# A recommendation tower on one core: features in two fp32r parts, the pair products in one fp32r pass with both triangles added, eleven one-hot tables, dense layers in fp32

## The chip, the cores and the metric

The kernel runs on one NeuronCore of a Trainium2 chip. The metric is the device time of one execution in microseconds; the time of a kernel is the median of its runs. Everything is fp32 in memory. TensorE (PE) can also take operands as fp32r, a reduced form of the same 32 bits, and this kernel uses it where it first splits a number into a high part and the remainder, so that two or three products of parts stand for one exact product.

## The reference

```python
e = stack([tbl_f[ids[:, f]] for f in range(27)], axis=1)        # [2048, 27, 128]; tables of 1000, 1250, 12500 or 125000 rows
x = einsum('bfd,bgd->bfg', e, e).reshape(B, 27 * 27)[:, TRIL]   # 351 pairs g < f of each example
h = concatenate([bottom, x, bottom], axis=1)                    # bottom: [2048, 128]; h: [2048, 607]
h = maximum(h @ W_top1 + b_top1, 0)                             # 607 x 512
h = maximum(h @ W_top2 + b_top2, 0)                             # 512 x 256
y = h @ W_top3                                                  # 256 x 1
```

The first and the last 128 rows of W_top1 meet the same input, so both kernels add them once.

## The kernel before, in words

The 2048 examples are worked through in eight halves of 256 examples (HALF), each of two tiles of 128 (TILE). Half 0 (FIRST) and half 1 are written out, halves 2 to 6 are a hardware loop, half 7 (LAST) is written out and has a layout and an ending of its own. All engines run their own program and meet at semaphores. A half has these stages.

**Features.** embT holds the 27 features of each example as columns, with the 128 components on the partitions. Ten of the thirteen tables of 1000 rows are looked up by a product: they stay in SBUF in a high and a low fp32r part (table, split once by ACT at L534 and DVE at L414), DVE makes one-hot columns from the ids (make_hot, L420 to L441: two instructions of 125x512 for a part, four parts for a unit of two tables), and PE multiplies (onehot_unit, L739: 32 matmuls of 256 columns for a unit, both parts added into one PSUM bank). ACT copies a unit's bank to embT (emb_hot, L553). The other 17 features are gathered by POOL, one indirect DMA for a feature and a tile of 128 examples (gather, L399), 34 for a half. PE transposes them, four features to a bank (transpose_tile, L751), and ACT copies the bank to embT (emb_tile, L560). The order is the list plan: hot 0, hot 1, tile 0's bank 0, hot 2, its bank 1, and so on; tile 1's banks come between the steps of layer 1 (LAYER1_STEPS, L242). POOL gathers for half i + 1 a bank of slots as soon as PE has transposed the same bank of half i (L395).

**Pair products.** Four examples make a group. One fp32 matmul multiplies the group's 107 columns with their 104 columns that can be second in a pair (pair_products, L772), 64 groups in a half. The profile counts each fp32 matmul as two records. A unit is eight groups in two PSUM banks; ps_gram has two such pairs of banks, so PE can be two units ahead. DVE copies one bank of a unit and ACT the other (L453, L572). SP writes the four diagonal blocks of the groups to DRAM (write_gram, L319) and reads the 351 pairs back as rows, in 29 DMAs whose runs are 128 bytes (read_pairs, L327). ACT and DVE split the pairs into a high and a low part (L586, L414).

**Dense layers,** one half behind. Layer 1 is done as three fp32r matmuls for each product (split_product, L780): 48 of 256 columns in a half. Layer 2 (L808) and layer 3 (L816) are fp32. Layer 1 of half i - 1 runs between the two tiles of half i, layer 2 and 3 between the units of the second tile.

**SP** issues its DMAs in one order (half, L338): ids for later units, write_gram, ids, the 29 reads, ids, the bottom input, ids, the write of the first tile, the store of y.

**LAST** keeps 32 columns for an example (embT_end), copies its products to gram_end, turns them with PE transposes instead of a trip to DRAM (relayout, pack_pieces, pairs_back), and then runs its own layers alone.

Of the kernel before, what the change touches and what calls it, by code (L numbers as in the profile page):

```python
# [6 lines left out]
ONEHOT_TABLES = 10  # L7
# [49 lines left out]
def dlrm_tower(nc, bottom, ids, ids_onehot, tables, w_bottom_a, w_pairs, w_bottom_b, b1, w2, b2, w3, scratch, out):  # L57
# [10 lines left out]
    TQ = (NG + FQ - 1) // FQ  # L68
    RAWS = 5
    units = [tuple(range(q, min(q + 2, NO))) for q in range(0, NO, 2)]  # L70
    VS = 2
    parts = [(n, v0) for n in range(len(units)) for v0 in range(0, VB, VS)]
    ID_SLOTS = 3
    HOT_SLOTS = 5
    assert len(units) == 5 and len(parts) % HOT_SLOTS == 0 and TQ == 5 and VP <= 128

    plan = ([("hot", 0), ("hot", 1), ("tile", 0, 0), ("hot", 2), ("tile", 0, 1), ("hot", 3), ("tile", 0, 2), ("hot", 4),
             ("tile", 0, 3), ("tile", 0, 4)] + [("tile", 1, u) for u in range(TQ)])  # L80
    BUILDS = len(plan)
    BUILD_BANKS, GRAM_BANKS = 2, 4


    banks = [use[1] % BUILD_BANKS if use[0] == "hot" else
             BUILD_BANKS + use[2] % GRAM_BANKS if use[1] == 0 else (use[2] + len(units)) % BUILD_BANKS for use in plan]

    def bank_slots(u):

        return range(u * FQ, min((u + 1) * FQ, NG))  # L90

    def nth(*use):
        return plan.index(use)

    HOTS = len(parts)
    HOTS_INSIDE = HOTS - len(units)
# [7 lines left out]
    def inside_before(a):  # L104

        return len([b for b in range(a) if not ends_unit(b)])

    GB = 8
    GU = TILE // GROUP // GB
    GRAMS = 2 * GU  # L110
    GC = GROUP * PG
    JT = TILE // GROUP
    GM = GROUP * FEATURES - 1
# [6 lines left out]
    CHUNK_READS = [len([r for r in reads if r[1] == c]) for c in range(3)]  # L120


# [14 lines left out]
    with ctx:  # L137
# [8 lines left out]
        KIB = 1024  # L146
        arena_at = (nc.sbuf_base + 31) // 32 * 32
        arena = sb("arena", [128, 20 * KIB // 4], fp32)

        weight_arena_at = (nc.sbuf_base + 31) // 32 * 32  # L150
        weight_arena = sb("weight_arena", [128, 14 * KIB // 4], fp32)
# [4 lines left out]
        def in_weight_arena(name, shape, dt, at):  # L156
            return nc.alloc_sbuf_tensor_at(name, shape, dt, offset=weight_arena_at + at)

        raw = in_arena("raw", [128, RAWS, VB * D], fp32, 0)
        gram = in_arena("gram", [GM, GROUP, PG, JT], fp32, 0)  # L160
        gram_end = in_arena("gram_end", [GR, PG, J], fp32, 0)
# [14 lines left out]
        def emb(i):  # L176

            return embT_end if is_half(i, LAST) else embT
# [762 lines left out]
```

## Time and profile before

| | us |
|---|---|
| median of 3 runs | 604.71 |
| the runs | 604.71, 605.19, 601.14 |
| the profiled execution | 607.47 |
| its span, first to last instruction | 605.6 |
| PE busy in the span | 445.4 (74%) |
| POOL busy | 274.3 (45%) |
| DVE busy | 202.0 (33%) |
| ACT busy | 158.1 (26%) |

The profile is one execution, with the time of each instruction. An engine's busy time is the time in which at least one of its instructions runs; PEld is the loading of weights into PE, which overlaps the matmuls. Waits, branches and the issue of DMAs are not busy time. The 1.9 us between the span and the execution's own time lie around the span. The mean granted clock of PE over the span was 0.845 of full speed. "Remote" as a releaser means that the trace shows nobody who ended the wait.

### The profile page before, as it was taken

The numbers are of one execution on the slowest core, as the hardware profiler recorded it, in microseconds if no ns is written. First come the engines' busy times: TensorE is split into PE (matmuls) and PEld (weight loads), VectorE is DVE, ScalarE is ACT, GpSimd is POOL, SyncE is SP. The second block draws the span as 40 slices with busy tenths as digits, with TensorE's granted clock in tenths as the row PEclk, the third lists the DMA queues.
The fourth block names the chain that finished last, engine by engine and source line by source line (L and its number), as shares of the span: only waits on it lengthen the run. The fifth ranks groups of instructions, "written<-read, shape, count | busy, mean of one in ns | idle before, by whom it ended". The sixth has DMA issues, their size and how long they took to land.

```text
span 605.6 us, 8875 instructions
## 1 busy us (share of the span) xinstructions
PE 445.4 (74%) x3158; PEld 408.8 (67%) x3158; DVE 202.0 (33%) x493; ACT 158.1 (26%) x305; POOL 274.3 (45%) x279
## 2 busy tenths in 40 slices
PE   0667166987499575977769866794957948599997
PEld 0666065977289564977649766494946948489986
DVE  3780022742046111543027220271304702056221
ACT  2342031324022231213212222122312314022533
POOL 6777647365705564073732637325470364600000
PEclk9988578889779795996859978598877969689999
DMA  6997213342213321255213642045220452212000
GB/s 156 227 240 167 52 49 73 69 102 67 52 41 80 97 63 35 53 95 77 63 26 72 90 77 52 22 80 93 74 53 17 86 116 53 52 40 43 10 1 1
DMA packets 49791, 44.19 MB, mean 73 GB/s; under 512 B 30310, under 2 KB 42094, under 8 KB 49768
## 3 DMA queue, kind: packets, MB, share of 16 engines
q1 hardware_dynamic: 39440, 24.26, 21.3%
q0 software_dynamic: 8704, 17.84, 11.4%
q10 hardware_dynamic: 1623, 1.79, 1.2%
q8 instruction: 13, 0.21, 0.1%
q14 instruction: 11, 0.08, 0.0%
HBM read 39.01 MB, written 4.85 MB: 72 GB/s over the span
## 4 chain that ended last, share of the span: by engine, by line
PE 63%; another core or an unknown queue 18%; issue 11%; ACT 4%; DMA 2%; DVE 1%; SPq 1%; ACTq 0%
PE ps_build L739 24%; PE ps_gram L772 17%; PE ps_dense L780 7%; PE ps_dense L808 6%; PE ps_gram L768 2%; ACT embT L560 2%; PE ps_build L751 2%; DMA raw<-tbl_dram 2%; PE ps_gram L751 1%; PE ps_dense L816 1%; PE ps_gram L780 1%; PE ps_build L808 1%; ACT gram L572 0%; ACT embT L553 0%
## 5 line engine op out<-in xcount | busy, mean ns | idle before, releaser
L399 POOL DMA_INDIRECT rows<-tbl_dram,idx x272 | 273.6, 1006 | 253.1 <-PE ps_gram L751 108.0
L772 PE MATMUL ps_gram<-embT 128*107 128x104 f32 x896 | 126.5, 302 | 99.2 <-ACT embT L560 42.1
L739 PE MATMUL ps_build<-hot,table 125*128 125x256 f32 x1280 | 175.4, 296 | 32.0 <-DVE table L414 16.7
L772 PEld LDWEIGHTS ps_gram<-embT 128*107 128x107 f32 x896 | 116.3, 213 | 110.6 <-issue 56.9
L739 PEld LDWEIGHTS ps_build<-hot,table 125*128 125x128 f32 x1280 | 166.0, 202 | 36.3 <-issue 36.1
L453 DVE COPY gram<-ps_gram 107x416 f32<-107x416 f32 x56 | 33.0, 590 | 291.0 <-remote 186.2
L439 DVE TENSOR_SCALAR hot<-id_raw 125x512 fp32r<-125x512 f32 x320 | 119.9, 433 | 23.4 <-PE ps_build L739 11.1
L572 ACT COPY gram<-ps_gram 107x416 f32<-107x416 f32 x56 | 28.3, 507 | 171.4 <-remote 82.4
L553 ACT COPY embT<-ps_build 128x512 f32<-128x512 f32 x40 | 32.2, 805 | 139.9 <-remote 56.8
L808 PE MATMUL ps_dense<-h,w2s 128*128 128x256 f32 x112 | 45.0, 544 | 22.8 <-issue 11.8
L808 PEld LDWEIGHTS ps_dense<-h,w2s 128*128 128x128 f32 x112 | 28.7, 274 | 36.4 <-issue 20.2
L780 PE MATMUL ps_dense<-pairT,w1p 120*128 120x256 f32 (+1 forms) x252 | 35.7, 287 | 0.5 <-DVE pairT L414 0.5
L780 PEld LDWEIGHTS ps_dense<-pairT,w1p 120*128 120x128 f32 (+1 forms) x252 | 33.0, 194 | 1.2 <-DVE pairT L414 0.7
L592 ACT ACTIVATE h<-ps_dense,b1s 128x256 f32<-128x256 f32 x28 | 13.3, 475 | 61.0 <-remote 37.6
L560 ACT COPY embT<-ps_gram 128x512 f32<-128x512 f32 (+1 forms) x40 | 23.5, 615 | 3.2 <-remote 2.7
L560 ACT COPY embT<-ps_build 128x512 f32<-128x512 f32 (+1 forms) x40 | 22.5, 606 | 6.8 <-remote 3.9
L429 DVE TENSOR_SCALAR id_raw<-id_raw,vocab 125x512 f32<-125x512 int32 x40 | 19.3, 481 | 7.9 <-DMA id_raw<-ids_onehot_dram 7.9
L751 PE MATMUL ps_build<-ident,rows 128*128 128x128 f32 x136 | 20.7, 291 | 0.0
L751 PE MATMUL ps_gram<-ident,rows 128*128 128x128 f32 x136 | 20.3, 273 | 0.3 <-issue 0.3
L780 PE MATMUL ps_dense<-botT,w1b 128*128 128x256 f32 x84 | 17.5, 314 | 0.8 <-issue 0.8
L534 ACT CAST table<-raw 125x1024 fp32r<-125x1024 f32 x10 | 10.5, 1049 | 27.5 <-DMA raw<-tbl_dram 23.0
L751 PEld LDWEIGHTS ps_build<-ident,rows 128*128 128x128 f32 x136 | 16.8, 151 | 0.8 <-issue 0.7
(60 smaller groups left out, 170.3 us busy)
## 6 DMA issues: line engine op xcount, KB each, us to landing
id_raw<-ids_onehot_dram SPq DMA_DIRECT2D x40, 256.0 KB
gram_dram<-gram SPq DMA_DIRECT2D x56, 84.5 KB
raw<-tbl_dram SPq DMA_DIRECT2D x10, 448.0 KB
rows<-tbl_dram,idx POOLq DMA_INDIRECT x272
bot<-bottom_dram SPq DMA_DIRECT2D x8, 128.0 KB
w1p_raw<-w_pairs_dram ACTq DMA_DIRECT2D x1, 720.0 KB
raw<-tbl_dram SPq DMA_DIRECT2D x10, 52.0 KB
w2s<-w_dram ACTq DMA_DIRECT2D x1, 512.0 KB
```

The source lines that it names most:

```text
L399: nc.gpsimd.indirect_dma_start(rows[:, t, s * D:(s + 1) * D], None, tables[f], bass.IndirectOffsetOnAxis(idx[:, 2 * i + t, f:f + 1], 0)).t ...
L429: nc.vector.tensor_scalar(shifted, id_raw[0:VP, n % ID_SLOTS, 0:w, :], vocab[0:VP, 0:1], None, ALU.subtract).then_inc(id_shifted, 1)
L439: last = nc.vector.tensor_scalar(hot[0:VP, a % HOT_SLOTS, v, 0:w, :], shifted, float(v0 + v), None, ALU.is_equal)
L453: nc.vector.tensor_copy(*gram_bank(u, 0)).then_inc(gram_dve, 1)
L553: nc.scalar.copy(emb(i)[:, :, f:f + n], src).then_inc(emb_done, 1)
L560: nc.scalar.copy(emb(i)[:, t * TILE:(t + 1) * TILE, u * FQ:u * FQ + n], src).then_inc(emb_done, 1)
L572: nc.scalar.copy(*gram_bank(u, 1)).then_inc(gram_act, 1)
L739: last = nc.tensor.matmul(bank[:, q * HALF:(q + 1) * HALF], table[0:VP, units[n][q], bits, row:row + D], hot[0:VP, a % HOT_SLOTS, v, q, :] ...
L751: last = nc.tensor.transpose(bank[:, f * 128:(f + 1) * 128], rows[:, t, s * D:(s + 1) * D], ident[:, :])
L772: last = nc.tensor.matmul(ps_gram[u % 2][0:GM, c:c + GC], embT[:, at:at + GROUP, :].rearrange("p k g -> p (k g)")[:, 0:GM], embT[:, at:at ...
L780: last = nc.tensor.matmul(bank, w(a), x(b), start=(first and m == 0), stop=(end and m == 2))
L808: last = nc.tensor.matmul(bank[:, 0:HALF], w2s[:, c, cols], h1[:, c, :], start=(c == 0), stop=(c == M1 - 1))
```

## The change

**Features.** emb holds two fp32r planes, high and low. For a one-hot unit PE writes the products of the table's high part and those of its low part to separate halves of the bank (a unit now takes two banks, ps_wide), and ACT copies both planes in one instruction of 128x1024. For a gathered bank ACT writes the high plane (emb_tile), and DVE then subtracts it from the bank to get the low plane (tile_low). An eleventh table goes by one-hot, as a unit of one table; 16 features are gathered, 32 DMAs in a half. The slots of one-hot columns go from five to four.

**Pair products.** One fp32r matmul for a group: the stationary operand is the group's 108 high columns, the moving operand 128 columns of the high plane and 128 of the low one (256 columns; 108 of each are used). A unit is four groups in two banks, 16 units in a half, still two units deep. ACT copies the high part times 0.5 to gram, then DVE adds the low part (empty_gram), and only then is the unit's PSUM free. Each pair's value is the sum of the two triangles, so both are read back: 29 DMAs for the lower triangle and 29 for the upper. SP issues the 29 lower and 6 of the upper, ACT the other 23, right after the copies of the first two one-hot units. DVE adds the two (add_pairs), three instructions.

**Dense layers.** Layer 1 is one fp32 matmul for each product, 16 in a half, and nothing is split there. Its steps move in between the units of the first tile.

**LAST** keeps its products in fp32 with 32 columns for an example; the one-hot parts are added in PSUM there.

```diff
-ONEHOT_TABLES = 10
+ONEHOT_TABLES = 11
-    HOT_SLOTS = 5
+    HOT_SLOTS = 4
...
+            def tile_low(i, t, u):
+                dve.wait_ge(emb_done, BUILDS * i + nth("tile", t, u) + 1)
+                src = tile_bank(t, u).rearrange("p (f b) -> p b f", f=FQ)
+                at = (slice(t * TILE, (t + 1) * TILE), slice(u * FQ, (u + 1) * FQ))
+                low_part(emb[:, LOW, at[0], at[1]], src, emb[:, HIGH, at[0], at[1]]).then_inc(emb_low, 1)
+            def empty_gram(i, v):
+                dve.wait_ge(gram_act, GRAMS * i + v + 1)
+                nc.vector.tensor_tensor(gram_home(v), gram_home(v), gram_part(v, LOW), ALU.add).then_inc(gram_dve, 1)
...
+            def features(i):
                 for a in range(HOT_SLOTS, HOTS):
                     make_hot(i, a)
+                    if not is_half(i, LAST) and a % UNIT_PARTS == UNIT_PARTS - 1 and a >= 3 * UNIT_PARTS - 1:
+                        tile_low(i, 0, a // UNIT_PARTS - 2)
+            def grams(i, dense=None):
                 for u in range(GU):
+                    empty_gram(i, u)
+                    if dense is not None and 1 <= u < 4:
+                        add_pairs(dense, u - 1)
+                    if u in (4, 5):
+                        tile_low(i, 1, u - 4)
+                tile_low(i, 1, 2)
+                make_hot(i + 1, 0)
+                make_hot(i + 1, 1)
+                tile_low(i, 1, 3)
                 for u in range(GU):
+                    empty_gram(i, GU + u)
+                    if u in (2, 5):
+                        make_hot(i + 1, 2 + u // 4)
```

On ACT and PE:

```diff
+            def read_uppers(i, c):
+                if c == 0:
+                    act.wait_ge(gram_out, TILE_OUT * 2 * (i + 1))
+                    act.sem_inc(reads_begun, 1)
+                for n, rc, p, a, b in reads:
+                    if rc == c:
+                        act.dma_start(upper[p:p + b - a, c, :]...).then_inc(pairs_in[c], 16)
+            def empty_gram(i, v):
...
+                act.wait_ge(grammed, GRAMS * i + v + 1)
+                nc.scalar.activation(gram_home(v), gram_part(v, HIGH), ACT.Copy, scale=0.5).then_inc(gram_act, 1)
...
                     if use[0] == "hot":
                         emb_hot(i, use[1])
+                        if use[1] < 2:
+                            read_uppers(dense, use[1])
...
+            def pair_products(i, v):
+                if v % GU == 0:
+                    features_ready(i, v // GU)
+                if v >= 2:
+                    pe.wait_ge(gram_dve, GRAMS * i + v - 1)
+                for g in range(GB):
+                    at = (v * GB + g) * GC
+                    wide = emb_flat[:, :, at - window(v):at - window(v) + GW]
+                    last = nc.tensor.matmul(gram_at(v)[0:GM, g * 2 * GW:(g + 1) * 2 * GW]...,
+                                            emb_flat[:, HIGH, at:at + GC], wide, ...)
...
+            def grams(i, dense=None):
+                transpose_tile(i, 1, 0)
                 for u in range(GU):
+                    pair_products(i, u)
+                    if dense is not None and u < 2:
+                        layer1_bottom(dense, u)
+                    if u == 2:
+                        transpose_tile(i, 1, 1)
+                    if dense is not None and u in (3, 4):
+                        layer1_pairs(dense, u - 3)
+                    if dense is not None and u == 5:
+                        layer1_bottom(dense, 2)
+                        layer1_pairs(dense, 2)
+                    if u == 6:
+                        transpose_tile(i, 1, 2)
+                transpose_tile(i, 1, 3)
+                if dense is not None:
+                    layer1_bottom(dense, 3)
+                    layer1_pairs(dense, 3)
                 for u in range(GU):
+                    pair_products(i, GU + u)
+                    if dense is not None and u < 4:
+                        layer2(dense, u // 2, range(u % 2 * 2, u % 2 * 2 + 2))
+                    if dense is not None and u == 4:
+                        layer3(dense)
```

PE's waits before a transposed bank change too: from the third bank of a tile on it waits until ACT and DVE have taken the bank two before (emb_done, emb_low), the first two banks of tile 1 wait for ACT's copy of hot 4, and the first two of tile 0 for all of DVE's additions of the half before. A one-hot unit waits for ACT's copy of the unit two before. SP's order for a half becomes: ids, write_gram, ids, the lower reads of chunk 0 (15 DMAs), ids, chunk 1 (8), ids, chunk 2 lower and upper (6 each), ids, ids, the first tile's write, the bottom input, the store.

## Rows read from the trace of the kernel before

**Rows 1.** The profile page's chain that ended last, by line of the kernel.
```profile
PE ps_build L739 24%; PE ps_gram L772 17%; PE ps_dense L780 7%; PE ps_dense L808 6%; PE ps_gram L768 2%; ACT embT L560 2%; PE ps_build L751 2%; DMA raw<-tbl_dram 2%; PE ps_gram L751 1%; PE ps_dense L816 1%; PE ps_gram L780 1%; PE ps_build L808 1%; ACT gram L572 0%; ACT embT L553 0%
```
**Rows 2.** Stretches by half: us; busy us of PE, PEld, DVE, ACT, POOL; clock; DMA share, GB/s.
```profile
0.00:94.90 94.90, 45.81 (x323) 42.65 (x323) 36.28 (x71) 23.72 (x32) 66.48 (x68) 0.84 0.63 144
94.90:175.00 80.10, 61.38 (x392) 53.27 (x392) 27.60 (x64) 20.09 (x37) 42.40 (x42) 0.83 0.29 66
...
247.60:320.20 72.60, 55.40 (x394) 51.17 (x392) 22.84 (x59) 17.89 (x34) 33.01 (x34) 0.81 0.34 65
...
539.10:605.60 66.50, 61.78 (x499) 58.33 (x497) 24.19 (x75) 25.57 (x66) 0.00 (x0) 1.00 0.10 22
```
**Rows 3.** Timeline of PE, half 3: start us, us, engine, line [idle before <-releaser].
```profile
247.61 7.91 PE L739 MATMUL ps_build<-hot,table 125*128 125x256 f32 x64
...
276.65 8.97 PE L772 MATMUL ps_gram<-embT 128*107 128x104 f32 x64 [7.26 <-ACT embT L560]
...
285.83 1.25 PE L780 MATMUL ps_dense<-pairT,w1p 120*128 120x256 f32 x9
...
307.58 0.33 PE L772 MATMUL ps_gram<-embT 128*107 128x104 f32 x1 [1.07 <-issue]
...
318.62 1.75 PE L772 MATMUL ps_gram<-embT 128*107 128x104 f32 x16
```
**Rows 4.** Timeline of POOL, half 3: its gathers, one row each.
```profile
256.76 1.16 POOL L399 DMA_INDIRECT rows<-tbl_dram,idx  x1 [21.15 <-PE ps_gram L751]
...
275.86 0.95 POOL L399 DMA_INDIRECT rows<-tbl_dram,idx  x1 [2.97 <-remote]
...
288.32 0.94 POOL L399 DMA_INDIRECT rows<-tbl_dram,idx  x1 [6.35 <-PE ps_build L751]
...
308.34 0.95 POOL L399 DMA_INDIRECT rows<-tbl_dram,idx  x1 [0.31 <-issue]
```
**Rows 5.** Timeline of ACT, half 3: copies that started late.
```profile
251.72 0.81 ACT L553 COPY embT<-ps_build 128x512 f32<-128x512 f32 x1 [3.34 <-PE ps_build L739]
...
275.02 0.77 ACT L553 COPY embT<-ps_build 128x512 f32<-128x512 f32 x1 [8.31 <-remote]
...
301.23 0.47 ACT L592 ACTIVATE h<-ps_dense,b1s 128x256 f32<-128x256 f32 x1 [6.20 <-remote]
```
**Rows 6.** Timeline of the first half: POOL's last gather, ACT behind it.
```profile
73.14 0.94 POOL L399 DMA_INDIRECT rows<-tbl_dram,idx  x1 [0.30 <-issue]
...
77.92 0.92 ACT L572 COPY gram<-ps_gram 107x416 f32<-107x416 f32 x2 [18.48 <-remote]
```
**Rows 7.** A stretch of the first half, between gathers; columns as in rows 2.
```profile
60.00:65.00 5.00, 0.56 (x6) 0.31 (x4) 0.00 (x0) 0.00 (x0) 3.78 (x5) 0.55 0.20 51
```
**Rows 8.** The page's DMA queues: packets, MB, share of 16 engines.
```profile
q8 instruction: 13, 0.21, 0.1%
```
**Rows 9.** Timeline of SP's DMA queue, half 3: gram write and pair reads.
```profile
248.67 1.57 SPq L325 DMA_DIRECT2D gram_dram<-gram  x4
...
254.74 12.03 SPq L335 DMA_DIRECT2D pairX<-gram_dram  x29
```
**Rows 10.** The page's costliest groups: busy us, mean ns | idle before, releaser.
```profile
L453 DVE COPY gram<-ps_gram 107x416 f32<-107x416 f32 x56 | 33.0, 590 | 291.0 <-remote 186.2
L439 DVE TENSOR_SCALAR hot<-id_raw 125x512 fp32r<-125x512 f32 x320 | 119.9, 433 | 23.4 <-PE ps_build L739 11.1
L572 ACT COPY gram<-ps_gram 107x416 f32<-107x416 f32 x56 | 28.3, 507 | 171.4 <-remote 82.4
...
L560 ACT COPY embT<-ps_gram 128x512 f32<-128x512 f32 (+1 forms) x40 | 23.5, 615 | 3.2 <-remote 2.7
...
L751 PE MATMUL ps_build<-ident,rows 128*128 128x128 f32 x136 | 20.7, 291 | 0.0
```
**Rows 11.** All groups by line: the remainders of pairs, on DVE.
```profile
L414 DVE TENSOR_TENSOR pairT<-pairX,pairT 120x256 fp32r<-120x256 f32 (+1 forms) x21 | 8.9, 424 | 24.3 <-ACT pairT L586 14.4 <-issue 9.9
```
**Rows 12.** Timeline of PE, end of the last half: layer 2 in fp32.
```profile
598.56 3.62 PE L808 MATMUL ps_build<-h,w2s 128*128 128x256 f32 x16
```

More of the change, by code:

```diff
@@ L119, in dlrm_tower @@
     reads = pair_reads()
-    CHUNK_READS = [len([r for r in reads if r[1] == c]) for c in range(3)]
+    CHUNK_READS = [2 * len([r for r in reads if r[1] == c]) for c in range(3)]
     DENSE = M1 + M2 + 1
@@ L498, in _, with half @@
+            def half(i):
+                features(i)
+                grams(i, i - 1)
             dve.wait_ge(consts_made, 1)
@@ L505, in _ @@
                     split_table(q)
-            for n in range(GRAMS):
-                empty_gram(FIRST, n // GU, n % GU)
-                if n >= GRAMS - HOT_SLOTS:
-                    make_hot(1, n - GRAMS + HOT_SLOTS)
+                if n >= 2:
+                    tile_low(FIRST, 0, n - 2)
+            grams(FIRST)
             half(1)
@@ L512, in _ @@
                 half(i)
-            half(LAST, False)
-            bottom_low(LAST)
+            dve.wait_ge(grammed, GRAMS * LAST)
+            nc.vector.memset(emb_end[:, :, FEATURES:PAD], 0.0).then_inc(pad_set, 1)
+            features(LAST)
+            for u in range(EU):
+                empty_end(0, u)
+                if u < 3:
+                    add_pairs(LAST - 1, u)
+            for u in range(EU):
+                empty_end(1, u)
             for u in range(0, RG, 2):
@@ L676, in _ @@
                 half(i, i - 1)
-            half(LAST, LAST - 1)
-            bottom_high(LAST)
+            features(LAST, LAST - 1)
+            emb_tile(LAST, 1, 0)
+            for u in range(EU):
+                empty_end(0, u)
+                if u == 1:
+                    emb_tile(LAST, 1, 1)
+            layer1(LAST - 1, 0)
+            emb_tile(LAST, 1, 2)
+            layer1(LAST - 1, 1)
+            emb_tile(LAST, 1, 3)
+            layer1(LAST - 1, 2)
+            layer1(LAST - 1, 3)
+            for u in range(EU):
+                empty_end(1, u)
+                if u < M2:
+                    layer2(LAST - 1, u)
+                if u == M2:
+                    layer3(LAST - 1)
             for u in range(1, RG, 2):
@@ L726, in onehot_unit @@
             def onehot_unit(i, n):
-                s = nth("hot", n)
-                bank = build_bank(i, s)
+                if n >= 2:
+                    pe.wait_ge(emb_done, BUILDS * i + nth("hot", n - 2) + 1)
+                if n == 1 and not is_half(i, FIRST):
+                    pe.wait_ge(gram_dve, GRAMS * i)
+                banks = hot_banks(n)
                 for a in parts_of(n):
@@ L777, in split_product, with features_ready @@
-            def split_product(bank, w, x, first=False, end=False):
-                for m, (a, b) in enumerate(((HIGH, HIGH), (HIGH, LOW), (LOW, HIGH))):
-                    last = nc.tensor.matmul(bank, w(a), x(b), start=(first and m == 0), stop=(end and m == 2))
-                return last
+            def features_ready(i, t):
+                pe.wait_ge(emb_done, BUILDS * i + (BUILDS - TQ if t == 0 else BUILDS))
+                if not is_half(i, LAST):
+                    pe.wait_ge(emb_low, TILES * i + TQ * (t + 1))
@@ L883, in _ @@
                 half(i, i - 1)
-            half(LAST, LAST - 1)
+            features(LAST)
+            end_grams(LAST - 1)
             relayout()
```

507 lines of the change are left out of this document (241 added, 266 removed).

## The prediction

> **What bounds the kernel now.** I read the chain of waits first. By line it is mostly PE: the one-hot products have 24% of the span and the pair products 17% of it [rows 1]. That says PE, but PE is only 74% busy, so I cut the span into halves. A steady half takes 72.6 us, of which PE is busy 55.4; the other 17.2 us are waits. Half 0 takes 94.9, half 1 80.1 and the last 66.5, and in the last, where POOL gathers nothing, PE waits for only 4.7 us [rows 2]. So there are two bounds in a half: PE's work, and something that holds everybody up while POOL is at work.
>
> The timelines of half 3 show what. One-hot and transposes go through without a hole from 247.61, then PE waits 7.26 us for ACT and starts the pair products at 276.65. Later single fp32 records come more than a microsecond apart with "issue" before them [rows 3]. ACT's copy of the last one-hot bank starts at 275.02 after 8.31 us that nobody is shown to end, and its last layer-1 step at 301.23 after 6.20 us of the same kind [rows 5]. Beside it stands POOL: its gathers run from 256.76 with hardly a hole, POOL itself has a hole of 2.97 us before 275.86, and the next burst is 288.32 to 309.3 [rows 4]. ACT's late start is at the end of the first burst, PE's slow stretch ends some 3 us behind the second. Half 0 shows it at its plainest: gathers run on until 74.08, ACT has nothing between 59.4 and 77.92 [rows 6], while the DMA engines are only 0.20 busy [rows 7]. So I read: in the course of a burst of gathers longer than some 8 to 10 us the other engines' hand-offs get slow, and all is normal again 1 to 4 us after it. What the mechanism is I can't see. In short bursts (five gathers from 275.86) PE does its 64 records in 8.97 us, near its rate.
>
> **PE's work, part by part** (steady half). An fp32r matmul of 256 columns takes 7.91 / 64 = 0.124 us. An fp32 matmul of the pair products is two records, so 1.75 / 8 = 0.22 us, and 8.97 / 32 = 0.28 where the clock is half for a part [rows 3]. An fp32 matmul of 256 columns takes 3.62 / 8 = 0.45 us [rows 12].
> Pair products: 64 x 0.22 to 0.28 = 14.0 to 17.9 us go, 64 x 0.124 = 7.9 come: -6.1 to -10.0. This price is for 256 moving columns with 108 stationary ones, a shape that the trace lacks; the nearest rows are the one-hot product at 0.124 and layer 1 at 1.25 / 9 = 0.139, which bound it (+1.0 us at the upper).
> Eleventh table: 16 x 0.124 = +2.0. Two transposes less: 2 x 0.15 = -0.3 [rows 10].
> Layer 1: 48 x 0.124 = 5.95 go, 16 x 0.45 = 7.2 come: +1.3. It is dearer in fp32, and the gain is on DVE and ACT, which lose the splits (three of 0.42 us on DVE [rows 11], the like on ACT), but DVE keeps three additions of that length.
> Sum on PE: -3.1 to -7.0. PE's own saving is thus small, and the rest hangs on how the new hand-offs fit.
>
> **The stage of features, 31 us.** ACT's queue is what changes. Times from the start of the half. SP's write of gram takes 1.57 us to issue and the reads began 7.1 us into the half (247.6 to 254.74); the 29 reads took 12.03, so 0.41 each [rows 9]. I let gram_out come at 6. ACT: hot 0's copy, now of 1024 elements, costs 0.81 [rows 5] at 512 and, with a fixed part of 0.2, 1.4 us (bounds 0.81 and 1.6). Then 15 issues x 0.41 = 6.2 end at 12.2; hot 1 at 13.6; 8 issues x 0.41 = 3.3 end at 16.9; only now the copy of the first gathered bank (0.62 [rows 10]), 17.6, which before was done 5 us earlier. DVE stands behind it in order: tile_low (0.7, between 0.42 for 256 elements [rows 11] and 0.8) ends at 18.4, and unit 3's one-hot columns come only after that, with the shift of the ids before them. PE, which would start hot 3 at 12.5 (three units of 3.97 and two banks of 0.3 behind them), starts it at 19.6 and ends it at 23.5. Behind: unit 4's columns at 23.9, hot 4 until 27.8, the last bank, hot 5 until 30.1, ACT's copies until 31. Before it was 29.0, from 247.61 to 276.65, with the 7.26 of waiting. So this stage gets some 2 us longer, but the gathers of tile 0 break up: eight from 8.5 to 18.5, then none until the third bank's transposes at about 24, so that the stall at the end of the stage has less to live on.
> The issue on ACT is 23 x 0.41 = 9.4 us; at nothing the stage would take 25, and that is one end. The other, 34, has the transfers late as well. DVE's sum stays below: 36 x 0.375 = 13.5 for columns, five shifts, four remainders, 19 us of 31.
>
> **The stage of products and layers, 27.5 us without hold-ups.** A unit is now four matmuls (0.5 us), ACT's copy (0.51 for 416 elements, so 0.53 for 432), DVE's addition from PSUM (0.59 for the copy of 416; the addition 0.65, bounds 0.59 and 0.8) [rows 10], and three hand-offs with the matmul's drain, 0.4 in all. Two units are in flight, so a unit costs (0.5 + 0.53 + 0.65 + 0.4) / 2 = 1.04 us against 0.5 of PE's work: 16 units 16.6 us instead of 8. DVE and ACT set this, and PE fills its holes with layers. Tile 0: eight units, three banks of transposes and layer 1 are 4 + 1.8 + 7.2 = 13 us on PE, and the first step waits for add_pairs, so 14. Then PE needs tile_low of the last bank, which stands behind 2 us of make_hot and another remainder on DVE: 3 us of nothing late there. Tile 1: four units with half a layer-2 step of 0.9 each, 1.4 x 4 = 5.6, layer 3 1.5, three units at 1.04, 10.5 in all. 14 + 3 + 10.5 = 27.5. Before it was 320.15 - 276.65 = 43.5.
>
> **Hold-ups.** Without them a half is 31 + 27.5 = 58.5. Gathers of a half are now 32 x 1.25 = 40 us. From the transposes of tile 0's third bank (24) on they run nearly without a break: four, four, then those of tile 1's first bank until 39; and again eight after the banks at the middle, 10 us. The hand-offs of the pair products lie in just these two. Before, the two bursts cost 7 [rows 3] and about 10 us. I take 3 for each, 6 in all, since each burst is 10 to 15 us and not 16 to 21 [rows 4]: a half of 64 to 65. The ends are 0 and the 10 of the second burst twice, 20.
>
> **The sum, in the time of the profiled execution.** Half 0: 94.9 + 4 = 99, an estimate: its unit of 16 x 0.124 = 2.0 and as much again for the transfer and the splits of the eleventh table; the products there wait for the end of the gathers as before. Half 1: 80.1 less the same 8 as in the loop, less the weights' splits, plus a queue behind half 0's gathers = 70. Five at 64 = 320. The last: 66.5 + 9 for features (31 against 22) + 1.3 x 2 for the two layer 1 = 78. Sum 567, and with the 1.9 outside the span 569. The profiled execution (607.47) is 0.46% above the median of the runs (604.71), so 566 for the median; the rivals are brought to the median in the same way.
>
> **Rivals.**
> Free run: gather bursts of 10 us cost nothing. For it: five gathers in a row cost nothing. Against it: the third burst part is 15 us. 97 + 64.5 + 5 x 58.5 + 78 = 532 in span, 531 at the median.
> Long hold-up: each of the two bursts takes 5 us, half 68.5: 99 + 74.5 + 342.5 + 78 = 594, so 593.
> Crawl, the one on the other side: the products now need three hand-offs for four groups, where before a bank of four went to one engine and back, and hand-offs are just what gets slow. In half 0 before, ACT copied no unit for 18.48 us [rows 6]. If nothing is made in the 15 us after tile 0's last gathers and three more go in features, a half is 31 + 27.5 + 17.5 = 76: 102 + 78 + 380 + 78 = 638, so 637. It decides from hold-ups of 12 us a half: 605.6 = 99 + 6h + 6 + 78 gives h = 70.4. Against it: the supply of gathers ends when PE stands still, since POOL waits for the transposes.
> Instruction fetch: the 17.2 us are holes in the supply of instructions and follow their number. PE's records go from 390 to 324 in a half, ACT's and SP's DMAs up: 58.5 + 17.2 x 324 / 390 = 72.8, and 99 + 79 + 364 + 78 = 620, so 619. Against it: this queue moved 13 packets in all [rows 8], and the stalls come in each half and end with POOL's bursts.
> The Trainium skill's page Runtime: NRT & Kernel Launch, section Instruction fetch mechanics, says that instructions come in blocks of 256 through a DMA queue of the engine's own and that a taken branch outside the window stalls. By that rule the loop would pay at each turn, and the time would be the 619 of this rival; the 13 packets in a span with five turns speak against it.
>
> **Chances.** Main 0.45, free run 0.20, long hold-up 0.12, crawl 0.16, fetch 0.05, and 0.02 for no change by chance. A measurement of this kernel tells about 1%. Faster by over 1%: 0.45 + 0.20 + 0.08 = 0.73; within 1% 0.07, with the upper part of the long hold-up; slower 0.20. The time is that of the main case, 566; its own range is 548 to 585. The range is 530 to 615: it takes the free run and the long hold-up in and leaves most of the crawl out.
>
> **What would show it.** Halves of 64 us by the starts of the first one-hot product; features 31 us with hot 3 late behind ACT's issues; fp32r pair products in 0.5 us for four; ACT and DVE alternating with PE at 1.04 us a unit; 58 reads; layer 1 in 1.8 us a step. It is wrong if one-hot unit 3 starts on time, if a unit of products takes over 1.5 us outside of gather bursts, or if the holes lie where POOL rests.

## The result and the profile after

| | before | after |
|---|---|---|
| median of 22 runs | 605.02 us | 613.49 us |
| lowest and highest | 600.05 to 612.66 | 605.80 to 652.09 |
| the profiled execution after | | 608.59, span 606.8 |

The ratio of after to before is 1.011, with a 95% interval of 1.007 to 1.014, so the changed kernel is about 1% slower; I had forecast 566 us. The ratio is taken over the undisturbed runs of both kernels, in which the changed kernel takes 605.8 to 613.8 us; the other runs of the table are slower executions of the same program.

The chain of waits of the changed kernel's page, by engine and by line:

```profile
PE 51%; issue 20%; ACT 7%; another core or an unknown queue 7%; DVE 6%; ACTq 5%; DMA 4%; SPq 1%; DVEq 0%
PE ps_wide L745 21%; PE ps_wide L782 10%; PE ps_dense L821 6%; ACTq L574 4%; PE ps_dense L832 4%; PE ps_wide L766 3%; ACT emb L556 3%; DMA gram_dram<-gram 3%; ACT gram L583 2%; PE ps_wide L800 2%; DVE gram L452 2%; PE ps_dense L811 2%; PE ps_dense L840 1%; ACT emb L566 1%
```

PE has 51% of it now, and "issue", DVE, ACT and ACT's DMA queue (L574, the reads of the upper triangle) have what PE lost. Where the time went is seen by half. Four stretches of the changed kernel, half 0, half 1, half 5 and the last, with columns as in [rows 2]:

```profile
0.00:109.67 109.67, 45.25 (x273) 40.97 (x274) 49.35 (x98) 32.51 (x41) 64.09 (x71) 0.80 0.59 133
109.67:179.85 70.18, 52.59 (x327) 47.60 (x325) 35.18 (x84) 24.46 (x37) 31.60 (x32) 0.83 0.35 74
394.75:466.02 71.27, 53.79 (x327) 47.63 (x325) 34.54 (x83) 23.96 (x37) 31.46 (x32) 0.86 0.33 72
536.32:606.80 70.48, 65.91 (x480) 60.49 (x478) 27.58 (x84) 22.23 (x58) 0.00 (x0) 1.00 0.15 28
```

Half 0 takes 109.7 us and not 94.9, half 1 takes 70.2 and not 80.1, the last 70.5 and not 66.5 [rows 2]. The five halves of the loop take 356.5 us by the starts of their first one-hot product (179.85 to 536.32), 71.3 each; before it was 72.8. So the change loses 14.8 us in half 0 and 4.0 in the last, and gains 10.0 in half 1 and 7.6 in the loop: +1.2 us between the spans.

Half 5 of both kernels by stage, features and then products with layers. The kernel before:

```profile
394.28:423.25 28.97, 21.29 (x181) 21.05 (x179) 13.76 (x38) 7.24 (x12) 12.77 (x13) 0.92 0.51 89
423.25:467.04 43.79, 34.05 (x213) 29.97 (x214) 8.89 (x20) 10.47 (x22) 20.20 (x22) 0.74 0.19 49
```

And the changed kernel:

```profile
394.75:431.19 36.44, 26.80 (x198) 25.76 (x197) 19.48 (x52) 10.97 (x12) 13.40 (x14) 0.88 0.42 87
431.19:466.02 34.83, 26.99 (x129) 21.88 (x129) 15.06 (x31) 12.99 (x26) 18.06 (x19) 0.83 0.23 57
```

Features went from 29.0 to 36.4 us, products and layers from 43.8 to 34.8. PE is busy for 53.8 us of the changed half, 1.6 less than before; DVE's busy time rose from 22.7 to 34.5.

PE's long holes in half 5 of the changed kernel, on the timeline (start, us, idle before):

```profile
414.46 6.22 PE L745 MATMUL ps_wide<-hot,table 125*128 125x256 f32 x32 [7.13 <-issue]
...
428.62 0.74 PE L745 MATMUL ps_wide<-hot,table 125*128 125x256 f32 x4 [1.79 <-DVE hot L440]
...
431.19 1.18 PE L782 MATMUL ps_wide<-emb 128*108 128x256 f32 x4 [0.54 <-ACT emb L556]
...
441.32 1.22 PE L821 MATMUL ps_dense<-pairX,w1p 120*128 120x256 f32 x2 [3.25 <-issue]
...
454.63 0.71 PE L782 MATMUL ps_wide<-emb 128*108 128x256 f32 x4 [2.55 <-DVE emb L416]
```

One-hot unit 3 starts 19.7 us into the half after 7.13 us of nothing, and its 32 products then take 6.22 us instead of 4.1, since the granted clock has gone to its half level (1.2 GHz) in the hole: it was 1.00 until 407.3 and is 0.50 from 414.4 to 418.0. There is another hole before the last of unit 5's columns, one before the third chunk of pairs, and one of 2.55 us ahead of tile 1's products. What stands in front of unit 3 is seen on ACT (with its DMA queue) and DVE:

```profile
401.66 6.22 ACTq L574 DMA_DIRECT2D upper<-gram_dram  x15
407.99 1.39 ACT L556 CAST emb<-ps_wide 128x1024 fp32r<-128x1024 f32 x1 [7.71 <-issue]
408.01 3.63 ACTq L574 DMA_DIRECT2D upper<-gram_dram  x8
411.75 0.65 ACT L566 CAST emb<-ps_wide 128x512 fp32r<-128x512 f32 x1 [2.37 <-issue]
...
412.43 0.69 DVE L416 TENSOR_TENSOR emb<-ps_wide,emb 128x512 fp32r<-128x512 f32 x1 [9.02 <-ACT emb L566]
```

ACT is done with hot 0's copy at 400.3, issues fifteen reads in 6.22 us, copies hot 1, issues eight more, and only at 411.75 makes the first copy of a gathered bank. DVE waits 9.02 us for it in tile_low, and unit 3's columns stand behind that.

Half 0 has its own hole. PE, ACT and DVE there:

```profile
45.62 6.31 PE L745 MATMUL ps_wide<-hot,table 125*128 125x256 f32 x32 [23.37 <-issue]
...
42.53 1.42 ACT L556 CAST emb<-ps_wide 128x1024 fp32r<-128x1024 f32 x1 [19.30 <-remote]
...
24.88 0.76 DVE L440 TENSOR_SCALAR hot<-id_raw 125x512 fp32r<-125x512 f32 x2 [5.18 <-remote]
33.35 0.85 DVE L440 TENSOR_SCALAR hot<-id_raw 125x512 fp32r<-125x512 f32 x2 [7.71 <-remote]
42.53 0.76 DVE L440 TENSOR_SCALAR hot<-id_raw 125x512 fp32r<-125x512 f32 x2 [8.34 <-remote]
```

PE's records of the first one-hot unit end at 22.25. DVE waits for the signal of each of the four parts of that very unit, and starts behind the last three at 24.88, 33.35 and 42.53, up to 9 us apart; the last of them is also what ACT waits for, and it starts in the same instant, 42.53. So it is not DVE or ACT that sleep. What PE has to signal comes late, while POOL gathers without a break (from before 14 until 45.25). Three groups of the page give the prices of the new instructions:

```profile
L782 PE MATMUL ps_wide<-emb 128*108 128x256 f32 x448 | 101.4, 361 | 54.5 <-issue 24.7
L452 DVE TENSOR_TENSOR gram<-gram,ps_wide 108x432 f32<-108x432 f32 x112 | 67.4, 603 | 145.0 <-ACT gram L583 86.0
...
L821 PE MATMUL ps_dense<-pairX,w1p 120*128 120x256 f32 (+1 forms) x168 | 51.8, 440 | 18.0 <-issue 11.4
```

The addition takes 603 ns, where I had taken 650. The pair products' group reads 101.4 / 448 = 0.226 us busy each; between the starts of neighbours without a wait, at full clock, it is 0.14 to 0.17.

### The profile page after: what moved, and what is told of

The parts are those of the page before. It is cut to its first block, busy times and chain, and to the rows that moved or that the text cites. A ratio compares the mean times of both kernels' runs of the same rounds, so it can differ in the third digit from the quotient of the medians.

```text
span 606.8 us, 8504 instructions
## 1 busy us (share of the span) xinstructions
PE 430.8 (71%) x2694; PEld 384.0 (63%) x2694; DVE 284.8 (47%) x667; ACT 199.2 (33%) x321; POOL 250.9 (41%) x263
## 3 DMA queue, kind: packets, MB, share of 16 engines
q1 hardware_dynamic: 47746, 27.06, 22.7%
## 4 chain that ended last, share of the span: by engine, by line
PE 51%; issue 20%; ACT 7%; another core or an unknown queue 7%; DVE 6%; ACTq 5%; DMA 4%; SPq 1%; DVEq 0%
PE ps_wide L745 21%; PE ps_wide L782 10%; PE ps_dense L821 6%; ACTq L574 4%; PE ps_dense L832 4%; PE ps_wide L766 3%; ACT emb L556 3%; DMA gram_dram<-gram 3%; ACT gram L583 2%; PE ps_wide L800 2%; DVE gram L452 2%; PE ps_dense L811 2%; PE ps_dense L840 1%; ACT emb L566 1%
## 5 line engine op out<-in xcount | busy, mean ns | idle before, releaser
L745 PE MATMUL ps_wide<-hot,table 125*128 125x256 f32 x1408 | 198.0, 303 | 99.0 <-issue 70.6
L745 PEld LDWEIGHTS ps_wide<-hot,table 125*128 125x128 f32 x1408 | 189.7, 210 | 102.8 <-issue 86.4
L440 DVE TENSOR_SCALAR hot<-id_raw 125x512 fp32r<-125x512 f32 (+1 forms) x384 | 135.4, 408 | 58.4 <-remote 28.1
L782 PE MATMUL ps_wide<-emb 128*108 128x256 f32 x448 | 101.4, 361 | 54.5 <-issue 24.7
L452 DVE TENSOR_TENSOR gram<-gram,ps_wide 108x432 f32<-108x432 f32 x112 | 67.4, 603 | 145.0 <-ACT gram L583 86.0
L782 PEld LDWEIGHTS ps_wide<-emb 128*108 128x108 f32 x448 | 74.4, 211 | 77.2 <-issue 39.4
L556 ACT CAST emb<-ps_wide 128x1024 fp32r<-128x1024 f32 (+1 forms) x42 | 58.6, 1395 | 176.6 <-PE ps_wide L745 81.1
L583 ACT ACTIVATE gram<-ps_wide 108x432 f32<-108x432 f32 x112 | 58.8, 531 | 100.4 <-PE ps_wide L782 41.3
L821 PE MATMUL ps_dense<-pairX,w1p 120*128 120x256 f32 (+1 forms) x168 | 51.8, 440 | 18.0 <-issue 11.4
L766 PE MATMUL ps_wide<-ident,rows 128*128 128x128 f32 x256 | 41.5, 287 | 0.6 <-ACT emb L556 0.5
```

The source lines that it names most:

```text
L440: last = nc.vector.tensor_scalar(hot[0:VP, a % HOT_SLOTS, v, 0:w, :], shifted, float(v0 + v), None, ALU.is_equal)
L452: nc.vector.tensor_tensor(gram_home(v), gram_home(v), gram_part(v, LOW), ALU.add).then_inc(gram_dve, 1)
L556: nc.scalar.copy(emb[:, :, :, f:f + n], bank.rearrange("p q (s b) -> p s b q", s=2)).then_inc(emb_done, 1)
L583: nc.scalar.activation(gram_home(v), gram_part(v, HIGH), ACT.Copy, scale=0.5).then_inc(gram_act, 1)
L745: last = nc.tensor.matmul(banks[:, at:at + HALF], table[0:VP, units[n][q], bits, row:row + D], hot[0:VP, a % HOT_SLOTS, v, q, :], start=(v ...
L766: last = nc.tensor.transpose(bank[:, f * 128:(f + 1) * 128], rows[:, t, s * D:(s + 1) * D], ident[:, :])
```

## The experiments

In all of them the kernel before was timed on the same chip, and ratios are to it; it took 595.24, 605.11 or 597.73 us there, so times of different experiments are best compared by their ratios. "A half" is a steady half, the mean of halves 2 to 6 by the starts of the first one-hot product.

**1. Take the gathers away: a_no_gather and b_no_gather.** Only half 0's rows are gathered, and all later halves use these rows, in the changed kernel and in the kernel before.

```diff
-            for i in range(1, HALVES):
-                for t in range(2):
-                    gather(i, t)
...
-                pe.wait_ge(rows_in[t][u], 16 * FQ * (i + 1))
+                pe.wait_ge(rows_in[t][u], 16 * FQ)
```

> The changed kernel, with POOL's gathers only for half 0; the later halves transpose the rows of half 0 again (so their gathered features are those of half 0). Theory A (while POOL issues gathers, what PE has done reaches the others late): a steady half falls from 71.3 to 58 to 63 us, and the waits for PE that nobody is shown to end are gone after half 0; the whole 520 to 550 us. Theory B (the holes come from instruction fetch or from the pair reads' traffic, both unchanged): a steady half stays over 68 us, the whole over 585.

> The kernel before, with POOL's gathers only for half 0, as in a_no_gather. Theory A: a steady half falls from 72.6 to 55 to 59 us, since 17 us of it were waits; the whole 490 to 520 us, and without gathers the kernel before is then faster than the changed one by 20 to 40 us: the changed kernel's own hand-offs cost more than its PE work saves. Theory B: over 585 us.

Measured: the changed kernel 529.31 us (ratio 0.890, 0.886 to 0.895), a half 58.8. The kernel before 442.39 us (ratio 0.744, 0.741 to 0.746), a half 46.7. The kernel before, one half by stage:

```profile
187.41:209.81 22.40, 21.29 (x180) 21.05 (x178) 13.53 (x38) 7.14 (x12) 0.00 (x0) 1.00 0.30 63
209.81:234.13 24.32, 24.32 (x213) 23.07 (x214) 8.79 (x20) 10.65 (x22) 0.00 (x0) 1.00 0.14 44
```

The changed kernel:

```profile
278.20:311.08 32.88, 25.45 (x198) 24.98 (x197) 19.07 (x52) 11.13 (x12) 0.00 (x0) 0.90 0.37 72
311.08:336.44 25.36, 21.65 (x128) 17.86 (x129) 15.00 (x31) 13.12 (x26) 0.00 (x0) 1.00 0.13 26
```

Theory A holds, and by more than it asked for in the kernel before. There PE is busy for 45.6 of 46.7 us, at full clock throughout. Its hold-ups were not the 17.2 us that PE stood idle but 72.8 - 46.7 = 26.1 us: the rest is in PE's busy time, 55.3 us a half with gathers and 45.6 without, since the records are longer at half clock and where single ones come far apart. The changed kernel's hold-ups are 71.3 - 58.8 = 12.5 us, and without gathers it is 12.1 us a half the slower of the two, nearly all of it in the features stage (in these two halves 32.9 against 22.4, the products 25.4 against 24.3).

**2. What in the gathers: b_plain, a_plain and b_iota.** First, each indirect DMA becomes a plain one of the same bytes, issued by POOL at the same place; the values are those of rows 0 to 127.

```diff
-                        nc.gpsimd.indirect_dma_start(
-                            rows[:, t, s * D:(s + 1) * D], None, tables[f],
-                            bass.IndirectOffsetOnAxis(idx[:, 2 * i + t, f:f + 1], 0)).then_inc(rows_in[t][u], 16)
+                        nc.gpsimd.dma_start(rows[:, t, s * D:(s + 1) * D],
+                                            tables[f][0:TILE, :]).then_inc(rows_in[t][u], 16)
```

> The kernel before, with each of POOL's 272 indirect DMAs replaced by a plain DMA of the same 128 rows of 512 bytes from the head of the same table, issued by POOL at the same places. If the hold-ups belong to the transfers or to POOL's software queue as such, a steady half stays at 68 to 75 us. If they belong to the indirect form (POOL's own work on the indices, 1.25 us for each), a steady half comes near the 46.7 us of b_no_gather, 47 to 55 us, and the whole is 445 to 500 us.

> The changed kernel with all 256 indirect DMAs replaced by plain ones of the same bytes, as in b_plain. No hold-up then, and the transfers are there: a steady half as in a_no_gather, 58 to 60 us, against 46.7 of b_plain; half 0 down from 109.7 to 72 to 85; 485 to 510 in all, against b_plain's 420. If the changed kernel's extra came from hold-ups, it would come to within 5 us a half of b_plain.

Then the indirect form stays, and the index is an iota, so the same rows are read as in b_plain.

```diff
+            nc.gpsimd.iota(first_rows[:, :], pattern=[[1, 1]], base=0, channel_multiplier=1).then_inc(rows_named, 1)
...
-                            bass.IndirectOffsetOnAxis(idx[:, 2 * i + t, f:f + 1], 0)).then_inc(rows_in[t][u], 16)
+                            bass.IndirectOffsetOnAxis(first_rows[:, 0:1], 0)).then_inc(rows_in[t][u], 16)
```

> The kernel before with the indirect form kept, but every index is the partition's own number, so each gather reads rows 0 to 127 of its table, as b_plain does. If the indirect form itself makes the hold-ups, a steady half stays at 70 to 75 us (590 to 610 in all). If the scattered rows in DRAM do, it comes down to 47 to 52 (420 to 450).

Measured: b_plain 420.03 us (ratio 0.695, 0.690 to 0.701), a half 46.7:

```profile
211.52:233.92 22.40, 21.29 (x180) 21.05 (x178) 13.54 (x38) 7.12 (x12) 7.75 (x14) 1.00 0.40 97
233.92:258.25 24.33, 24.33 (x214) 23.08 (x214) 8.80 (x20) 10.64 (x22) 11.41 (x21) 1.00 0.42 105
```

All transfers are there (105 GB/s in the second stretch; the software queue moves 8704 packets, as in the kernel before), and the stages are those of b_no_gather to 0.01 us. One burst of seventeen on POOL's timeline:

```profile
195.96 9.41 POOL L399 DMA_DIRECT2D rows<-tbl_dram  x17 [6.75 <-PE ps_build L750]
```

0.55 us each, where an indirect one takes 1.25. b_iota took 601.9 us (ratio 1.014, 1.003 to 1.025), its halves 71.6 on average, two of them:

```profile
244.85:315.68 70.83, 54.32 (x394) 50.01 (x392) 22.82 (x58) 17.67 (x34) 33.70 (x34) 0.81 0.31 67
315.68:387.83 72.15, 54.54 (x393) 50.16 (x392) 23.12 (x58) 17.71 (x34) 33.00 (x34) 0.86 0.29 66
```

So neither the bytes, nor the queue, nor the scattered rows hold PE up, but the indirect form as POOL carries it out. A plain DMA also keeps POOL for less than half the time; whether the length of POOL's work or its kind matters, these runs don't part. a_plain took 514.41 us (ratio 0.870, 0.862 to 0.878), a little over the 510 that I had as the upper end, a half 59.9:

```profile
268.39:302.32 33.93, 26.40 (x198) 25.93 (x197) 19.13 (x52) 11.10 (x12) 8.59 (x17) 0.85 0.42 95
302.32:328.72 26.40, 21.92 (x129) 17.77 (x129) 14.94 (x31) 12.92 (x26) 8.54 (x16) 1.00 0.24 73
```

With no hold-up in either kernel the change costs 514.4 against 420.0 us on the chips of these two runs (0.870 against 0.695 of the same kernel before), so it is slower by a quarter. That is the change's own price. Much of it lies in half 0, which took 87.9 us in a_plain, over my 72 to 85, and 71.3 in b_plain:

```profile
0.00:87.89 87.89, 49.42 (x272) 45.04 (x273) 48.44 (x98) 32.72 (x41) 36.26 (x71) 0.83 0.68 166
```

```profile
0.00:71.34 71.34, 41.76 (x323) 40.02 (x323) 37.75 (x74) 23.98 (x33) 37.66 (x73) 0.95 0.81 195
```

So indirect gathers cost half 0 of the changed kernel 109.7 - 87.9 = 21.8 us and that of the kernel before 94.9 - 71.3 = 23.6, about the same, and the change itself costs it 16.5. The first pair product starts at 65.7 and not at 55.5, so 10.2 of the 16.5 are in the features and 6.3 behind them; no run takes these apart further.

**3. What makes the features stage longer: a_ng_low_later and a_ng_no_uppers,** both on top of a_no_gather, so that no hold-up blurs them. The first moves tile 0's tile_low one unit later in DVE's order.

```diff
-                    if ... a >= 3 * UNIT_PARTS - 1:
-                        tile_low(i, 0, a // UNIT_PARTS - 2)
+                    if ... a >= 4 * UNIT_PARTS - 1:
+                        tile_low(i, 0, a // UNIT_PARTS - 3)
...
+                if not is_half(i, LAST):
+                    tile_low(i, 0, TQ - 1)
```

> a_no_gather with tile_low of tile 0 one unit later. The features stage of a steady half is 32.9 us in a_no_gather against 22.4 in b_no_gather. If DVE's order makes the excess, it falls to 25 to 27 us and the half to 51 to 53 (the whole 480 to 495 us); if ACT's issues do, it stays over 30.

The second leaves out the 29 reads of the upper triangle and adds the lower one to itself.

> a_no_gather without the 29 reads of the upper triangle: add_pairs adds the lower one to itself, so the upper triangle's sums are left out. DVE's order is as in the changed kernel. If ACT's 23 issues are what DVE stands behind, the features stage falls to 24 to 27 us and the half to 49 to 52 (470 to 490 us in all); if the order alone costs, it stays at 30 or more.

One half by stage, the order changed:

```profile
270.01:297.10 27.09, 23.98 (x199) 23.28 (x197) 18.97 (x52) 11.10 (x12) 0.00 (x0) 1.00 0.40 82
297.10:324.11 27.01, 23.31 (x129) 19.16 (x129) 14.99 (x31) 13.13 (x26) 0.00 (x0) 0.94 0.11 31
```

And the upper reads left out:

```profile
312.46:336.83 24.37, 23.47 (x198) 23.24 (x197) 18.87 (x52) 11.25 (x12) 0.00 (x0) 1.00 0.43 76
336.83:363.82 26.99, 23.29 (x129) 19.18 (x129) 14.98 (x31) 13.14 (x26) 0.00 (x0) 0.94 0.10 31
```

The features stage falls from 32.9 to 27.1 and to 24.4 us, the half from 58.8 to 53.8 and to 51.4. (The whole times of both vary, 480.7 to 504.5 and 473.8 to 486.4. In the profiled executions the halves of the loop are steady and half 0 takes 108.8 and 107.6 us; that the spread is half 0's is my guess.) 24.4 is the 22.4 of the kernel before and the 2.0 of the eleventh table. So 8.5 us are from the upper reads, issued by ACT ahead of its copies, and 5.8 of these only because DVE's columns stood behind them. The remaining 2.7 can be ACT's issues or the traffic of the reads, which went with them. With the order changed the half stays above my 51 to 53, since the products take 27.0 us at a mean clock of 0.94 in four of five halves, where a_no_gather has 25.4 at 1.00 in four of five.

**4. What sets the pace of products and layers: a_ng_double_add.** In a_ng_no_uppers, a second DVE instruction of the same size ahead of the addition.

```diff
+                nc.vector.tensor_copy(gram_part(v, HIGH), gram_part(v, LOW))
                 nc.vector.tensor_tensor(gram_home(v), gram_home(v), gram_part(v, LOW), ALU.add).then_inc(gram_dve, 1)
```

> a_ng_no_uppers with a second DVE instruction of the same size, a copy inside PSUM, ahead of each addition that frees a unit of pair products. If the round of PE, ACT and DVE sets the pace of the products (two units in flight), each of 16 units gets half of 0.6 us longer: +4 to +7 us in a half of 51.4, 510 to 530 us in all. If PE sets it, less than +1 us a half.

```profile
306.58:330.94 24.36, 23.46 (x198) 23.23 (x197) 19.52 (x54) 11.29 (x12) 0.00 (x0) 1.00 0.42 78
330.94:358.81 27.87, 22.12 (x129) 17.93 (x129) 21.75 (x45) 13.24 (x26) 0.00 (x0) 1.00 0.13 28
```

The halves average 53.2 us against 51.35: +1.9, between the two forecasts (484.72 to 509.35 us in all). But the clock differs. In a_ng_no_uppers the products run at a mean clock of 0.94 in all five halves; here two have 1.00 and three 0.94, of which one is

```profile
277.07:306.58 29.51, 23.76 (x128) 19.12 (x129) 21.74 (x45) 13.23 (x26) 0.00 (x0) 0.94 0.15 28
```

At equal clock the price is 2.5 us, still between the forecasts: 29.5 against 27.0 at 0.94, and 27.9 against the 25.4 of a_no_gather at 1.00. On PE's timeline 1.4 of the 2.5 have come by the end of the first layer-1 step, 0.6 more at the wait for tile_low ahead of tile 1, and 0.5 in the last three units, which have no layer work between them; the units with layer work between them cost nothing more. So the round of PE, ACT and DVE binds for some units only. In the rest PE itself is late: in the stage of the upper-less kernel it is busy for 23.3 of 27.0 us, only 1.0 less than in the kernel before, part of that at half clock behind its hole.

One half of this run, 306.58 to 358.81, is at full clock throughout, with PE's work of the changed kernel in it: PE is busy for 23.46 + 22.12 = 45.6 us. In the kernel before without gathers it was 21.29 + 24.32 = 45.6. By busy time the change saves PE nothing.

**5. Cures in the full kernel: a_low_later, a_low_later_5, a_low_later_up_sp.** The order of experiment 3 with all work in place; then the same kernel in a longer series; then with all 58 reads on SP's queue too.

> The changed kernel, with each tile_low of tile 0 one unit later in DVE's order in halves 1 to 6, so that the one-hot columns of unit 3 no longer stand behind ACT's first copy of a gathered bank. Theory: one-hot unit 3 starts 12 to 14 us into a half, not 19.7, no half clock there, and a half is 4 to 8 us shorter: 565 to 590 us in all. Rival (ACT's 23 DMA issues set the stage's end whatever DVE's order is): unit 3 starts early but the pair products still start 34 to 36 us into the half; 605 to 612 us.

> a_low_later again, with more rounds, for an interval against the kernel before: a ratio of 0.955 to 0.985. It should stay below the kernel before by more than 1%.

```diff
                 read_lowers(0)
+                read_uppers(0)
                 next_ids(i, 2, at, 5)
                 read_lowers(1)
+                read_uppers(1)
...
-                        if use[1] < 2:
-                            read_uppers(dense, use[1])
```

> The full changed kernel with both cures that are possible without leaving work out: tile_low of tile 0 one unit later, and all 58 reads issued by SP (uppers of chunk 0 and 1 behind the lowers of the same chunk), none by ACT. If the two causes are as I think, features start no later than in the kernel before: 555 to 580 us, at or below a_low_later's 582. If 58 issues on SP (24 us) bring the pairs late, layer 1 waits and it is 585 to 610.

Measured: a_low_later 567.7 to 589.5 us in four runs, with the kernel before at 595.24; the longer series 579.07 us (ratio 0.976, 0.970 to 0.983), so it is faster than the kernel before, and by the ratios (0.976 against 1.011) than the changed one. The half with the shortest features stage:

```profile
310.15:338.06 27.91, 24.04 (x198) 23.33 (x197) 19.17 (x52) 11.40 (x12) 11.98 (x12) 1.00 0.48 102
338.06:377.09 39.03, 27.15 (x128) 21.67 (x129) 15.04 (x31) 13.01 (x26) 19.02 (x20) 0.83 0.23 59
```

Unit 3 starts 14.1 us into this half, at full clock. Over the five halves of the loop features take 29.7 us on average, 5.9 less than in the changed kernel, and products 37.4, 1.7 more, so a half is 67.1 and not 71.3. So over a quarter of the gain is given back; in the half shown it is half. Why is open: twelve gathers in a row lie over the start of the products here (from 333.2) as they do in the changed kernel (from 429.1). With the reads on SP it is 591.88 us (ratio 0.979, 0.971 to 0.987), above my 555 to 580: by the ratio no better. The rival of that forecast, late pairs, isn't what the stages show: its products take 35.9 us on average, less than a_low_later_5's, and its features 29.7 to 33.2, under gathers. In one of its halves ACT's copy of the fifth one-hot unit starts so, behind eight gathers in a row:

```profile
342.05 1.43 ACT L560 CAST emb<-ps_wide 128x1024 fp32r<-128x1024 f32 x1 [8.96 <-remote]
```

**6. Break half 0's burst: a_start_wait.** POOL waits before tile 1's gathers of half 0 until PE has built the second one-hot unit.

```diff
             pool.wait_ge(idx_in[1], 16)
+            pool.wait_ge(built, nth("hot", 1) + 1)
             gather(0, 1)
```

> The changed kernel, with POOL waiting before the gathers of tile 1 of half 0 until PE has built the second one-hot unit. Theory A: the hole of 23 us on PE behind the first one-hot unit is gone, and half 0 takes 93 to 100 us instead of 109.7: 595 to 600 us in all. Rival (the hole is from the table loads or from four slots of one-hot columns instead of five): the hole stays, 608 us or more.

591.75 us (ratio 0.993, 0.988 to 0.997), and half 0 takes 109.7 as before. PE's timeline shows both ends of it:

```profile
28.03 6.73 PE L746 MATMUL ps_wide<-hot,table 125*128 125x256 f32 x32 [5.73 <-DVE table L417]
...
98.06 2.01 PE L783 MATMUL ps_wide<-emb 128*108 128x256 f32 x8 [15.09 <-DVE emb L417]
```

The hole behind the first unit is gone (the second starts at 28.0 and not at 45.6), so the rival is out. But one of 15.09 us has come in the products, at the place where the postponed gathers run. The hold-up is moved, not cured; the half was not shortened, and my number for it missed. The whole time is nevertheless below the changed kernel's by the ratios (0.993 against 1.011): in the profiled executions 2.5 us come from half 1 and 7.6 from the loop, whose program is the same. Why, I don't know.

## Why the prediction was wrong

The steps of the sum, in the time of the profiled executions:

| step | forecast | measured |
|---|---|---|
| half 0 | 99 | 109.7 (87.9 in a_plain, without hold-ups) |
| half 1 | 70 | 70.2 |
| a half without hold-ups | 58.5 | 58.8 (a_no_gather) |
| hold-ups in a half | 6 | 12.5 |
| five halves (at 64; 58.5 + 6 is 64.5) | 320 | 356.5 |
| the last half | 78 | 70.5 |
| sum | 567 | 606.8 |

- **The step that failed is the hold-ups.** I took 3 us for each of two bursts, 6 in a half, since bursts would be 10 to 15 us long and not 16 to 21. They cost 12.5 a half, which makes 33 of the 40 us in the sum. That they belong to POOL's gathers was right (experiment 1). That the shorter bursts would leave so little was not: in half 5 the gathers come as four, four, four, twelve and eight. Their part shows in the features stage, 36.4 us against 32.9 without gathers, where I had put none, and most of it in the products, 34.8 against 25.4. The lower clock behind each hole, which I counted nowhere, is in it.
- **Behind it lies the split of the kernel before,** which I took from PE's busy time: 55.4 us of work and 17.2 of hold-ups. Without gathers it is 46.7 and 26.1. So I had the hold-ups fall by 11.2 (17.2 to 6), and they fell by 13.6 (26.1 to 12.5); but I had all the rest grow by 3.1 (55.4 to 58.5), and it grew by 12.1 (46.7 to 58.8). That is why a half came out 1.5 us shorter and not 8.
- **Half 0.** I put the change's own part at 4 us and let the hold-up stay. The hold-up stayed, 21.8 us after 23.6. The change's own part was 16.5 (experiment 2), and that is the miss. The 23 us hole at the start is a hold-up, with PE's signals up to 9 us apart, but experiment 6 shows that the half is no shorter without it.
- **The features stage:** the mechanism was right in each step. Unit 3 started at 19.7 us, forecast 19.6; ACT's fifteen issues took 6.22 us, forecast 6.2. The stage without gathers took 32.9 us against my 31; unit 3's 32 products at a lowered clock, 5.8 us for 4.1, are most of the difference.
- **The stage of products:** 25.4 us without gathers, forecast 27.5. But the reason was half right. I had the round of three engines at 1.04 us set the pace, and doubling DVE's part cost 2.5 us a half and not 5.
- **PE's saving** was 0 and not 3.1 to 7.0 (experiment 4). I set the fp32 product's 0.22 to 0.28 us, from rows that were in part at half clock, against the fp32r price of the one-hot product, 0.124, which has a long row of its kind. At full clock 64 products of the one form keep PE busy for 13.0 us (0.20 each) and 64 of the other for 12.4: four to a unit, mixed with other work, they start 0.14 to 0.17 apart, and the end of each unit counts too.
- **The last half:** 70.5 and not 78. In it DVE does no tile_low, and its unit 3 starts after 13.4 us though ACT issues its reads there too; its features stage took 25.3 us and not 31. I had carried the delay over without looking at the condition in the diff.
- **The rivals.** "Crawl" came nearest: it put the hold-ups at 17.5 us and its break-even at 12, worked out with 99 for half 0 and 78 for the last; 12.5 were measured, beside 109.7 and 70.5. Its reason isn't borne out: more hand-offs did not make the changed kernel lose more, but less, 0.39 us for each gather against 0.77 in the kernel before. Instruction fetch is out: with PE's instructions unchanged and plain DMAs the holes were gone. b_plain's loop turns five times, and a half takes 46.7 us with PE busy for 45.6. So the rule on fetch in the Trainium skill's page Runtime: NRT & Kernel Launch, section Instruction fetch mechanics, did not decide here; no run shows whether the branch's target lay inside the window of which that rule speaks.
- **What I never asked** is what the kernel before would be without hold-ups. With both free the change is 12.1 us a half slower. That the two kernels came out within about 1% is the gathers' doing: they cost the kernel before 26.1 us a half and the changed one 12.5. I take it that a half with waits of its own loses less to them; no run tests that.

## What to carry to other kernels

Before reshaping the work around a bound engine, take the suspected disturber away in a copy of the kernel that is allowed to compute something else: here one such run showed that 26 of 73 us a half were not PE's work, and a second that the change replaced a schedule in which PE waits for 1 us a half by one in which it waits for 11. DMA issues placed on a computing engine cost 0.41 us each ahead of everything behind them, and through another engine's in-order queue they can hold up work that needs none of them. When an engine's busy time includes stretches at half clock, its idle time understates what the waits cost.

## What the runs showed of the hardware

- POOL's indirect DMAs hold PE up, and plain DMAs of the same bytes by the same engine don't: 72.8 and 46.7 us a half, with the same PE program. 34 gathers cost 26.1 us, 0.77 us each. In their course what PE signals reaches DVE and ACT up to 9 us apart, and the records of fp32 matmuls start 0.7 or 1.4 us apart, as here in the kernel before. Which part of POOL's work does it, and by what path, is open; it wasn't tried with fewer or larger indirect DMAs.

```profile
304.04 0.50 PE L772 MATMUL ps_gram<-embT 128*107 128x104 f32 x1 [0.39 <-issue]
304.75 0.50 PE L772 MATMUL ps_gram<-embT 128*107 128x104 f32 x1 [0.21 <-issue]
306.18 0.33 PE L772 MATMUL ps_gram<-embT 128*107 128x104 f32 x1 [0.92 <-issue]
```

- An indirect DMA of 128 rows keeps POOL for 1.25 us, a plain one for 0.55.
- Where the gathers go, the hold-up goes: in half 0 it came back where they had been moved to. In the changed kernel, with bursts of four to twelve and waits of its own, it is 12.5 us for 32 gathers, 0.39 each; what the length of a burst does by itself wasn't measured.
- At full clock an fp32 matmul of 256 columns takes 0.45 us, an fp32r one 0.124 in a row of its kind and 0.14 to 0.17 in units of four, mixed with others. An fp32 one of 104 columns takes 0.20.
